# Writing out the fifteen turns of a two-slot decoder loop on every engine

### What does this kernel compute?

```python
x = _layernorm(x + _L0_attn_ref(x, ...))       # 16 heads over pooled keys
x = _layernorm(x + _L0_xattn_ref(x, ctx, ctx, ...))  # gated linear attention, 8 heads
x = _layernorm(x + _L0_ffn_ref(x, ...))        # quantised feed-forward
x = _layernorm(x + _L1_attn_ref(x, ...))       # convolution, state scan, gate
x = _layernorm(x + _L1_xattn_ref(x, ctx, ...)) # 16 heads over the context
x = _layernorm(x + _L1_ffn_ref(x, ...))        # signed weights
return x
```

### What does the change do?

On all five engines the hardware loop becomes a Python loop, so that the fifteen turns stand one after the other in each engine's code. The turn number is then a constant, and so is every value that a wait compares with. The order of the instructions in each stream stays. On ScalarE the note of which activation table is loaded is cleared once, ahead of the first turn, and no longer at the loop's end. The branches on data in the state scan stay.

```diff
-            with sp.Fori(0, LAST) as i:
+            for i in range(LAST):
                 for s in PAIR:
                     next_x(s, (i, 0), i * SLOTS + (SLOTS + s))
                     next_c(s, (i, 0), i * SLOTS + (SLOTS + s))
...
-            with g.Fori(0, LAST) as i:
+            for i in range(LAST):
                 half(1, (i, 0), 0, (i, 0))
                 half(0, (i, 1), 1, (i, 0))
...
-            table[0] = None
-            with act.Fori(0, LAST) as i:
-                here[0], first = i, count[0]
+            first, table[0] = count[0], None
+            for i in range(LAST):
+                here[0], count[0] = i, first
                 half(1, (i, 0), 0, (i, 0))
                 half(0, (i, 1), 1, (i, 0))
...
-            with pe.Fori(0, LAST) as i:
+            for i in range(LAST):
                 half(1, (i, 0), 0, (i, 0))
                 half(0, (i, 1), 1, (i, 0))
...
-            with dve.Fori(0, LAST) as i:
-                here[0], first = i, count[0]
+            first = count[0]
+            for i in range(LAST):
+                here[0], count[0] = i, first
                 half(1, (i, 0), 0, (i, 0))
                 half(0, (i, 1), 1, (i, 0))
```

### Where does the old version spend its time?

The page is one execution under the profiler, slowest core; times in us unless marked ns, Lnnn a source line. Parts: engine busy times, 40 slices in busy tenths (PEclk is TensorE's granted clock), DMA queues, the critical chain, the costliest instruction groups (busy, mean ns, idle before and its releaser), DMA issues.

```text
span 4207.4 us, 54545 instructions
## 1 busy us (share of the span) xinstructions
PE 3260.9 (78%) x19407; PEld 2169.5 (52%) x19594; DVE 2212.6 (53%) x5041; ACT 1569.0 (37%) x2496; POOL 457.2 (11%) x793
## 2 busy tenths in 40 slices
PE   4348878788887878788788878878888888788876
PEld 4225555555555555555555555555555555555544
DVE  0335555555555545555564555556555565545552
ACT  0224334443343343334344343433443344343431
POOL 1001111111111110111111011111011111100100
PEclk9668999998898988888998888889888899888886
DMA  5200000000000000000000000000000000000000
GB/s 165 57 23 8 4 17 3 17 4 11 7 4 17 4 17 4 10 8 4 17 4 17 4 10 8 4 17 4 17 4 10 8 4 17 4 17 4 3 4 3
DMA packets 62059, 58.87 MB, mean 14 GB/s; under 512 B 16054, under 2 KB 58203, under 8 KB 61691
## 3 DMA queue, kind: packets, MB, share of 16 engines
q1 hardware_dynamic: 59516, 45.65, 3.7%
q0 software_dynamic: 2176, 8.39, 0.7%
HBM read 41.43 MB, written 12.59 MB: 13 GB/s over the span
## 4 chain that ended last, share of the span: by engine, by line
issue 46%; PE 22%; DVE 16%; ACT 7%; POOL 4%; DVEq 0%; POOLq 0%; DMA 0%; SPq 0%; ACTq 0%
PE PS L1147 5%; DVE arena L1852 3%; PE PS L1469 2%; POOL rstd L738 2%; PE PS L1167 2%; DVE MX L1917 2%; POOL arena L770 2%; PE PS L1352 1%; PE PS L1141 1%; ACT L852 1%; PE PS L1500 1%; ACT arena L1033 1%; PE PS L1384 1%; PE PS L1445 1%; DVE arena L1861 1%
## 5 line engine op out<-in xcount | busy, mean ns | idle before, releaser
L738 POOL TENSOR_TENSOR rstd<-rstd,mhalf 128x2 f32<-128x2 f32 x224 | 168.4, 752 | 2481.9 <-DVE rstd L1678 2481.9
L1469 PE MATMUL PS<-arena,KX 32*128 32x256 f32 x2048 | 379.4, 499 | 59.3 <-ACT arena L1033 49.3
L1033 ACT ACTIVATE arena<-PS 128x1024 f32<-128x1024 f32 x256 | 261.3, 1021 | 439.7 <-PE PS L1469 437.5
L1167 PE MATMUL PS<-wgT,identb 128*128 128x512 bf16 x1023 | 327.2, 441 | 14.3 <-issue 7.8
L1917 DVE TENSOR_REDUCE MX<-PS 128x8 f32<-128x2048 f32 x128 | 293.4, 2292 | 67.3 <-PE PS L1445 64.2
L1469 PEld LDWEIGHTS PS<-arena,KX 32*128 32x128 f32 x2048 | 224.6, 234 | 188.6 <-issue 103.4
L864 ACT ACTIVATE xT<-PS 128x512 f32<-128x512 f32 x160 | 96.0, 600 | 537.3 <-PE PS L1141 537.3
L1147 PE MATMUL PS<-xT,inW 128*128 128x256 f32 x1024 | 241.8, 391 | 35.6 <-ACT xT L959 35.6
L1748 DVE SCALAR_TENSOR_TENSOR arena<-PS,arena 128x384 f32<-128x384 f32 x256 | 130.3, 550 | 238.7 <-PE PS L1255 238.7
L1807 DVE TENSOR_TENSOR arena<-arena,PS 128x1024 f32<-128x1024 f32 x64 | 78.2, 1221 | 325.0 <-ACT arena L936 325.0
L852 ACT ACT_TABLE_LOAD x190 | 243.8, 1283 | 3.3
(11 more groups left out here) (269 smaller groups left out, 6357.6 us busy)
## 6 DMA issues: line engine op xcount, KB each, us to landing
xall<-in_x POOLq DMA_DIRECT2D x8, 1024.0 KB, 6.7
xin<-in_x SPq DMA_DIRECT2D x32, 256.0 KB
cin<-in_ctx SPq DMA_DIRECT2D x32, 256.0 KB, 2.7
out_dram<-Y SPq DMA_DIRECT2D x32, 256.0 KB, 2.2
keys_d<-keysS SPq DMA_DIRECT2D x1, 2048.0 KB
vals_d<-valsT SPq DMA_DIRECT2D x32, 64.0 KB
keys<-keys_d SPq DMA_DIRECT2D x32, 64.0 KB
vals<-vals_d SPq DMA_DIRECT2D x32, 64.0 KB
```

Of the source, the lines that this page charges most:

```text
L738: G.tensor_tensor(rstd[s][:], rstd[s][:], mhalf[:, 0:TB], ALU.pow).then_inc(ln_rstd[s], 1)
L1033: A.activation(PT[s][p % PTN].rearrange("p u t n -> p (u t n)"), bank(s, 2, 2), ACT.Exp, scale=XD ** -0.5).then_inc(pt_made, 1)
L1167: T.matmul(bank(s, k), identb[:], wgT[:, 0, 0:512], start=True, stop=True)
L1469: last = T.matmul(bank(s, 2 + v)[:, sb_ * S:(sb_ + 1) * S], KX[s][rows(j), c, toks(sb_)], QX[s][rows(j), c, :], start=True, stop=True)
```

### How long did it take before?

| | |
|---|---|
| time, median of 3 runs | 4179.37 us (4154.66 to 4187.4) |
| time of the profiled execution | 4209.33 us |
| span of the profiled execution | 4207.4 us |
| PE (TensorE matmul) busy | 3260.9 us, 78% |
| DVE (VectorE) busy | 2212.6 us, 53% |
| ACT (ScalarE) busy | 1569.0 us, 37% |
| POOL (GpSimd) busy | 457.2 us, 11% |
| mean granted TensorE clock | 0.869 of full speed |
| chain that ended last | issue 46%, PE 22%, DVE 16%, ACT 7%, POOL 4% |
| instructions in the trace | 54545 |

### What happened to the run time?

The kernel now needs 2.6% less time.

| | before | after |
|---|---|---|
| time, median | 4179.2 us (4154.66 to 4187.4) | 4070.73 us (4052.92 to 4080.99) |
| ratio | | 0.9735, 95% interval 0.968 to 0.979 |
| time and span of the profiled execution | 4209.33 us, 4207.4 us | 4080.99 us, 4079.1 us |
| mean granted TensorE clock | 0.869 | 0.887 |

The kernel got 108 us faster, and the forecast range of 4085 to 4160 us was missed on the fast side. First the page of after: instructions, busy time by engine, and the chain of work that ended last.

What follows compares the result with a forecast made beforehand. TensorE was taken to bound the kernel, busy 95 to 102 us of each half of 117 to 126 us. Removing 14 jumps back was to save 59 us: 4179 - 59 = 4120 us, range 4085 to 4160 us.

Steps and rivals of the forecast that it cites:

- The jump back: VectorE idle 3.3 us ahead of a turn's first instruction, 14 times; each jump makes TensorE lose 2.7 + 1.5 = 4.2 us.
- the term: Gain from taking out 14 jumps back at 4.2 to 4.7 us: 59 to 66 us, low end 46, 59 taken.
- The prediction's sum: Only the 14 jumps back counted, 59 us off 4179 us; nothing for register arithmetic or straight code being fetched.
- The step that failed: Register arithmetic on all engines, beneath waits for other engines, and fetching straight code: both counted as nothing.
- the one half that was already written out: The half behind the loop: 119.6 us, as long as a second half with register waits, so no loss from straight code.
- The rival: 31 scan data branches wait for targets, 6.6 us each over VectorE and TensorE: 205 us more, about 4325 us; chance slower 0.05.
- the next eight matmuls: TensorE's matmuls after its wait for ScalarE's activation of the convolution: 3.48 us instead of 1.94, counted as 1.5 us per jump.

### Why was the prediction wrong?

**The main cause.** Two jumps, at which an engine stands until a packet of instructions has come in, held TensorE up; writing out the turns took the first away and made most of the second short, and TensorE's granted clock rose from 0.869 to 0.887 with that. The first is VectorE's jump back, 3.3 us at the head of 14 turns: with VectorE alone written out and the other four loops kept, the kernel took 4091 us, 91 us less than before. The second is TensorE's own jump over the path of the state scan that these inputs never take: in the loop it took over 1 us in 31 of 32 sequences, 87.7 us for all 32; written out, in 11 of 32, 42.6 us. With TensorE's branch and that path left out and all five loops kept, the kernel took 4081.7 us, 92 us less than before; written out without them it took 4054.7 us. So without that jump, the change is worth 27 us instead of 108.

**The jump back: the right place, with a price that isn't fixed.** The prediction held that the jump back lies on the path, since TensorE waits for what VectorE does behind it, and priced it at 59 us for 14 jumps. That it lies on the path is shown. With the loop put back on VectorE alone the kernel took 4125 us, 55 us over the changed one, and with a stretch of useless work of about the same length in place of the jump 4110 us, 40 us over it; both stand near the term. But taken out of the kernel before, alone, VectorE's loop was worth 91 us, and without TensorE's branch all five loops together cost 27 us. The prediction's sum has no place for this dependence.

**The step that failed** is the sentence that counts nothing for straight code and for register arithmetic, because the one half that was already written out took 119.6 us, as long as a second half in the loop. The sum had 59 us, and 108 came. With everything but VectorE's loop written out, the kernel took 4125 us, 57 us under the kernel before, where the sum had nothing. With TensorE's loop put back beside VectorE's only 28 us of this were left, and TensorE's long jumps were 31 again instead of 11. The half that was taken as a sample proved nothing: its own jump over the untaken path took 2.2 us, as in the loop. In the changed kernel one jump in three is that long, and a single half can't show what the others will do. The register arithmetic is rightly counted low: with the branch gone, all five loops, registers and jumps back together cost 27 us.

**The rival had the right place and the wrong sign.** It said that the scan's branches might wait longer for their target in straight code. On TensorE they waited less: 21 of 32 jumps took 0.29 to 0.33 us, where before 31 of 32 took 1.7 to 3.8 us.

**The clock was sized from the next eight matmuls only.** The prediction added 1.5 us to a jump because those matmuls took 3.48 us instead of 1.94. But TensorE's busy time fell by 87 us in all, from 3260.9 to 3174.1 us for the same matmuls, with the granted clock up from 0.869 to 0.887. So two thirds of the 128 us between the profiled executions is the same work done with more of it at the higher of the two clock levels, 2.4 instead of 1.2 GHz. By the clock on record, the first half of a turn, which stands behind the jump back, spent 31.2 us at the lower level before and 20.5 us after, and 8.3 us of this difference lie over 40 us into the half, while TensorE's waits for the two jumps stand some 8 and 24 us into it. Halves with equal work show its size: 113.5 us at a mean granted clock of 0.95, 122.9 us at 0.86. The Trainium skill says in "TensorE: Matmul & The Clock Gate", section "Part 1: The HAM clock gate (the "warmup" mystery)", that the slower clock is the default and activity lifts it; the traces agree in so far as the two kernels in which TensorE waits less have the higher clock, 0.887 and 0.892 against 0.869.

**What stays open.** The gains don't add. VectorE alone written out brought 91 us, TensorE's branch alone left out 92 us, and both together, with all else written out, 119 us. That the clock joins them is argued from its rise in each of these runs; no run held the clock still. How much of the 55 us on VectorE's loop alone is its register work, beyond the 40 us of the lost time, is within the scatter. By what the loops of ScalarE, GpSimd and SyncE cost their 28 us (5 to 36 us by its interval) is not shown. Leaving out TensorE's branch also shortens its code, 177 packets of instructions instead of 223, so that the 92 us stand for both together.

### What carries over to other kernels?

Look for jumps in the trace of the engine that bounds the kernel, jumps over a path not taken as well as jumps back; "issue" ahead of an instruction behind a branch is their mark, and an instruction packet under the jump, in the record of DMA, shows what it waits for. When a wait on TensorE goes away, compare the busy time of the same matmuls before and after, or the halves at their granted clock: here the clock gave back twice the wait. One piece of the kernel that already has the new form is no sample when its like vary by 7 us.

### What did the runs show of the hardware?

A jump over code that isn't run took about 0.3 us on TensorE when no instruction packet fell under it, and over 1 us when one was under way or, three times with VectorE alone written out, had just come in. In the changed kernel TensorE's 32 jumps take either 0.29 to 0.33 us or 2.5 to 3.9 us; in the loops the long ones take from 1.1 us on. The place in the code decides for the most part: with the loop put back on VectorE alone, which leaves TensorE's code as it is, the same 21 are short and the same 11 long; with useless work on VectorE, and TensorE's code again as it is, one of the 11 took 0.39 us, its packet having come in 1.0 us ahead of it. With more filler matmuls ahead of the branch, inside the loop, all 32 took 0.28 to 0.34 us. The Trainium skill gives about 108 ns for a compare-and-branch ("Advanced Engine Details and Errata", section "Control Flow Timing"); here the tests at the head of the scan, which don't jump, take 65 to 89 ns, but the shortest of the jumps 0.28 us and the long ones up to 3.9 us, so the measurement decides. The same page's section "ISA Cache" speaks of instructions held in cache lines of 16 KB, 256 instructions; the packets on TensorE's instruction queue, of which one came in for each long jump, have 16 KB each and agree with that size. No run here moved the code step by step, to show which places are cheap.
